# Preparing the first chunk of the second layer inside the first stage, and storing fewer doubled tap rows for the second image

**Profiler page.** How to read it: one execution, slowest core, us unless ns; L and a number is a source line. 1 busy time by engine, 2 the same in 40 slices (tenths; PEclk the granted TensorE clock), 3 DMA queues, 4 the chain that set the end, 5 groups by cost and what they waited for, 6 DMA issues and landing times.

```text
span 2567.3 us, 29348 instructions
## 1 busy us (share of the span) xinstructions
PE 2321.2 (90%) x10316; PEld 1911.7 (74%) x10316; DVE 1560.4 (61%) x3126; ACT 1231.5 (48%) x2393; POOL 694.2 (27%) x629
## 2 busy tenths in 40 slices
PE   7999998889873789999999999999999999998960
PEld 5888886777752668888888888888888888886850
DVE  4113125345534678988889988889883224556664
ACT  5444442333321455656555656556652224445664
POOL 0000003322323135554555545555530000000000
PEclk9999998889985889999999999999999999998985
DMA  7999999999998579998889999999983121116679
GB/s 252 288 285 271 303 265 319 332 328 315 341 295 320 211 250 348 337 326 325 315 322 346 328 322 330 310 333 346 325 296 111 45 74 40 43 54 233 238 263 391
DMA packets 328012, 691.68 MB, mean 269 GB/s; under 512 B 20664, under 2 KB 170040, under 8 KB 321464
## 3 DMA queue, kind: packets, MB, share of 16 engines
q1 hardware_dynamic: 223160, 310.50, 38.3%
q0 software_dynamic: 86272, 320.58, 35.1%
q10 hardware_dynamic: 18432, 58.73, 5.7%
HBM read 443.38 MB, written 246.35 MB: 269 GB/s over the span
## 4 chain that ended last, share of the span: by engine, by line
PE 76%; DMA 13%; DVE 4%; SPq 3%; ACT 2%; issue 1%; POOL 0%; ACTq 0%; DVEq 0%; POOLq 0%
PE bank L138 21%; PE bank L140 21%; PE bank L139 21%; DMA vwide<-vb 7%; PE bank L1235 4%; PE bank L1237 3%; PE bank L1236 3%; DMA xin<-in_x 2%; DMA xt<-x 1%; PE bank L1259 1%; SPq L362 1%; DVE z L1181 1%; DMA xb<-x 1%; DMA stage<-in_wl 1%; SPq L372 1%
## 5 line engine op out<-in xcount | busy, mean ns | idle before, releaser
L546 POOL DMA_INDIRECT g<-vwide,tbl x576 | 665.9, 1156 | 855.2 <-DVE a L862 417.4
L138 PE MATMUL bank<-x1h,wlh 128*128 128x512 f32 x1536 | 603.5, 393 | 2.9 <-DVE x1l L1068 2.9
L140 PE MATMUL bank<-x1h,wll 128*128 128x512 f32 x1536 | 600.5, 391 | 0.0
L139 PE MATMUL bank<-x1l,wlh 128*128 128x512 f32 x1536 | 600.2, 391 | 0.0
L878 DVE SCALAR_TENSOR_TENSOR a<-g,tbl,a 128x256 f32<-128x256 f32 x1258 | 538.3, 476 | 38.3 <-DMA g<-vwide,tbl 38.2
L573 ACT ACTIVATE g<-g,tbl 128x256 f32<-128x256 f32 x972 | 409.7, 499 | 185.4 <-DMA g<-vwide,tbl 178.4
L138 PEld LDWEIGHTS bank<-x1h,wlh 128*128 128x128 f32 x1536 | 289.2, 188 | 63.8 <-issue 3.3
L140 PEld LDWEIGHTS bank<-x1h,wll 128*128 128x128 f32 x1536 | 289.0, 188 | 62.1
L139 PEld LDWEIGHTS bank<-x1l,wlh 128*128 128x128 f32 x1536 | 289.3, 188 | 60.8
L1235 PE MATMUL bank<-w2h,o1h 128*128 128x512 f32 (+1 forms) x640 | 249.5, 390 | 66.0 <-ACT vb L626 66.0
L626 ACT ACTIVATE vb<-bank 128x512 f32<-128x512 f32 (+1 forms) x320 | 166.7, 556 | 286.7 <-DMA vwide<-vb 196.5
(11 more groups left out here) (142 smaller groups left out, 3138.5 us busy)
## 6 DMA issues: line engine op xcount, KB each, us to landing
vwide<-vb SPq DMA_DIRECT2D x128, 1152.0 KB, 12.5
xin<-in_x SPq DMA_DIRECT2D x64, 512.0 KB, 9.6
xf<-in_x SPq DMA_DIRECT2D x32, 1024.0 KB, 7.1
x<-xf ACTq DMA_DIRECT2D x32, 1024.0 KB, 6.6
out<-z SPq DMA_DIRECT2D x128, 256.0 KB, 4.8
xb<-x SPq DMA_DIRECT2D x38, 512.0 KB, 4.8
t<-ts ACTq DMA_DIRECT2D x64, 256.0 KB, 5.2
tb<-t POOLq DMA_DIRECT2D x16, 1024.0 KB, 5.2
```

The costliest lines, as they stand in the source:

```text
L138: nc.tensor.matmul(out, wh, xh, start=first, stop=False)
L139: nc.tensor.matmul(out, wh, xl, start=False, stop=False)
L140: return nc.tensor.matmul(out, wl, xh, start=False, stop=last)
L546: pool.indirect_dma_start(slot[:].rearrange("p a c -> p (a c)"), None, d["vwide"][img], bass.IndirectOffsetOnAxis(ap=at[:, i, tap(u), 0:1] ...
```

**Starting point.**

| | before |
|---|---|
| median of 3 runs | 2558.26 us (2552.52 to 2558.26) |
| the profiled execution | 2569.15 us, its span 2567.3 us |
| TensorE busy | 2321.2 us, 90% of the span |
| VectorE busy | 1560.4 us, 61% |
| ScalarE busy | 1231.5 us, 48% |
| GpSimd busy | 694.2 us, 27% |
| DMA | 691.68 MB, 269 GB/s over the span |

**Task.**

```python
# layer 0, x is (2, 1024, 64, 64); bn = batch norm with given statistics
out = relu(bn(conv1x1(x, w1)))                 # 1024 -> 256 channels
offset = conv3x3(out, w_off, b_off)            # 18 channels: dy, dx of 9 taps
# deform_conv3x3: at each pixel and tap, bilinear mix of 4 pixels at the shifted position, then w2
out = relu(bn(deform_conv3x3(out, offset, w2)))
x1 = relu(bn(conv1x1(out, w3)) + x)            # 256 -> 1024
# layer 1
t, p, g = Wt @ x1, Wp @ x1, Wg @ x1            # 1024 -> 512 channels, per pixel
att_k = sum over (c, h, w) of a_k * p**k * g   # k = 0, 1, 2, per image
y = sum over k of att_k * a_k * t**k
z = Wz @ y                                     # 512 -> 1024
result = normalize(z over the whole image) * gn_w + gn_b + x1
```

**Patch.** Image two stores seven taps doubled (`vwide`) and two singly (`vone`); a unit of those two makes two gathers per pixel group instead of one. The front stage gathers 36 units by step 15 instead of 45 by step 17, and the middle the rest, 18 a chunk. The sums of the first chunk are loaded in step 15, transposed in step 16 and expanded in steps 16 and 17, into banks and buffers of their own. In the middle the second half of a chunk's sums is transposed after q = 3 instead of q = 2, with what follows from it. The order in which w2 is loaded and split, and the engine that writes the padding rows, change too.

```diff
-WIDE = (TAPS, TAPS)
+WIDE = (TAPS, 7)
...
-ALONE = 5
+ALONE = 4
...
-            if s == 9 and point > 2 or 10 <= s <= 16 and point not in (0, 4) or s == 17 and point < 6:
+            if s == 9 and point > 2 or 10 <= s < 15 and point or s == 15 and point in (1, 3):
...
-    return [p for p in range(PAIRS) for e in [next(i for i, n in enumerate(ENDS) if n >= TAPS * p + TAPS)] if e + 2 == k]
+    return [p for p in range(PAIRS) for e in [next(i for i, n in enumerate(ENDS) if n >= TAPS * p + TAPS)] if e + (2 if e < len(F_ENDS) - 2 else 1) == k]
...
+    ACL0 = m.put("acl0", [128, TILES, CMID], at=STAGE_AT[2])
+    O2H0, O2L0 = (m.put(n, [128, KMID, NPX], f32r, at=R5 + at * KB) for n, at in (("o2h0", 5), ("o2l0", 20)))
...
+    def o2_tiles(n):
+        return (O2H, O2L) if n else (O2H0, O2L0)
+
+    def transpose_bank(n, k):
+        return BANK[5 + k] if n else BANK[k]
+
+    def expansion_bank(n, o):
+        return BANK[(0, 1, 5, 6)[o % 4]] if n else BANK[o % 2]
 
...
                 sp.dma_start(dst[:], d[src]).then_inc(bn_in, 16)
-            for k in range(KMID):
-                sp.dma_start(W2R[:, k, :], d["w2"][:, k, :]).then_inc(w2_in[k], 16)
+            for i in range(XR, 2 * XR):
+                load_x(i)
+            for j, (lo, hi) in enumerate(VGROUPS):
+                if j == 2:
+                    load_x(2 * XR)
+                sp.dma_start(W2R[:, :, lo:hi], d["w2"][:, :, lo:hi]).then_inc(w2_in[j], 16)
             for dst, src in ((WO, "woff"), (SEL, "sel")):
                 sp.dma_start(dst[:], d[src]).then_inc(wo_in, 16)
...
+            for s in range(ALLC + 1):
+                for i in range(max(4 * s + 2 * XR, 2 * XR + 1), 4 * s + 2 * XR + 3):
+                    if i < 4 * ALLC:
+                        load_x(i)
+                if s == 0:
+                    load_x(2 * XR + 3)
+                if s == ALLC - 1:
+                    for p in range(2):
+                        sp.wait_ge(ao_out, 16 * (p + 1))
+                        sp.dma_start(ACL0[:, 2 * p:2 * p + 2, :], d["acc"][p]).then_inc(acl0_in[p], 16)
+                    for w in range(2):
+                        stage(w)
+                if s == ALLC:
+                    for h in range(2):
+                        load_xf(0, h)
+                if s:
+                    for t in range(TILES):
+                        store_v(s - 1, t)
+                        if t == 0 and 4 * s + 2 * XR + 3 < 4 * ALLC:
+                            load_x(4 * s + 2 * XR + 3)
+                        if s == ALLC and t == 0:
+                            sp.wait_ge(tr_done, TILES)
+                            stage(2)
+                        if s == ALLC and t:
+                            stage(2 + t)
+                        if s == ALLC and t == 3:
+                            stage(6)
+                if s > 4 and s % 4 == 2:
+                    table((s - 6) // 4)
+
+
             def load_acl(p):
-                if p == 0:
+                if p == 2:
                     for b in range(2):
                         sp.wait_ge(vb_out[b], vb_count(TILES * ALLC, b))
                 sp.wait_ge(ao_out, 16 * (p + 1))
-                at_least(sp, tr_done, 2 * p)
+                sp.wait_ge(tr_done, 2 * p)
                 sp.dma_start(ACL[:], d["acc"][p]).then_inc(acl_in, 16)
 
-            for h in range(2):
-                load_xf(0, h)
-            load_acl(0)
-            for w in range(7, 9):
-                stage(w)
-            load_acl(1)
-            for w in range(9, 12):
+            for w in range(7, 12):
                 stage(w)
...
+            def o2(n):
+                if n == 0:
+
+                    act.wait_ge(yp_done, ALLC - 2)
+                if n == 1:
+                    act.wait_ge(op_done, ALLC)
+                act.wait_ge(tr_done, TILES * (n + 1))
+                for k in range(KMID):
+                    bank = transpose_bank(n, k)
+                    nc.scalar.activation(bank[:], bank[:], ACT.Relu, bias=BI2[:, k:k + 1], scale=SC2[:, k:k + 1]).then_inc(o2_done, 1)
+                at_least(act, w3_done, KIN * n)
+                for k in range(KMID):
+                    act.wait_ge(o2_done, KMID * n + k + 1)
+                    nc.scalar.activation(o2_tiles(n)[0][:, k, :], transpose_bank(n, k)[:], ACT.Copy).then_inc(o2h_done, 1)
+
...
                 if s == ALLC:
-                    for w in range(4):
+                    for w in range(2):
...
+                if s == ALLC:
+                    o2(0)
+                if s == 0:
+                    w2_high(0)
+                    w2_high(1)
...
+                if s == ALLC + 1:
+                    split_high(3)
...
+                if s >= ALLC:
+                    x1_pair(0, 2 * (s - ALLC))
...
+                if s >= ALLC:
+                    x1_pair(0, 2 * (s - ALLC) + 1)
+                if s == ALLC:
+                    split_high(2)
                 store_sums(7 * s + 6)
...
+                elif k == 0:
+                    act.wait_ge(w3_done, KIN)
+                    act.wait_ge(yp_done, ALLC)
+                    act.wait_ge(v_done, 5 * TILES * ALLC)
...
-            o2(0)
-            for k in range(KIN):
-                x1(0, k)
             for k in range(KIN):
                 x1_high(0, k)
             for h in range(2):
                 store_x1(0, h)
-            for w in range(6, 10):
+            for w in range(4, 10):
                 split_high(w)
             for c in range(ALLC):
                 n = c + 1
                 for q in range(10):
+                    if n < ALLC and q == 4:
+                        o2(n)
                     p_gather(c, q, True)
                     if q % 3 == 0 and KCP * c + q // 3:
...
-                    if n < ALLC and q == 3:
-                        o2(n)
...
+                    if n < ALLC and q == 5:
+                        o2_low(n)
...
-                    if n < ALLC and q == 4:
-                        o2_low(n)
...
-                if tile == 0:
-                    pe.wait_ge(w2l_done, KMID)
...
                     at_least(pe, v_ev, count - 3)
+                    if tile == 0:
+                        pe.wait_ge(w2l_done, j + 1)
...
+            def transposes(n, i):
+                if n == 0 and i == 0:
+                    pe.wait_ge(cst_in, 48)
+                    pe.wait_ge(o1_done, KMID * ALLC)
+                if n == 1 and i == 0:
+                    pe.wait_ge(off_done, ALLC)
+                if i == 0:
+                    at_least(pe, xr_done, KIN * n)
+                if i % 2 == 0 and n:
+                    pe.wait_ge(acl_in, 16 * (2 * n + i // 2 - 1))
+                elif i % 2 == 0:
+                    pe.wait_ge(acl0_in[i // 2], 16)
+                for k in range(KMID):
+                    tile = ACL[:, i % 2, 128 * k:128 * k + 128] if n else ACL0[:, i, 128 * k:128 * k + 128]
+                    last = nc.tensor.transpose(transpose_bank(n, k)[:, 128 * i:128 * i + 128], tile, IDENT[:])
+                last.then_inc(tr_done, 1)
+
+            def expand_pair(n, i):
+                high, low = o2_tiles(n)
+                if n == 0 and i == 0:
+                    pe.wait_ge(wl_done, 2)
+                if i == 0:
+                    pe.wait_ge(o2l_done, KMID * (n + 1))
+                if n == CHUNKS + 1 and i == 0:
+                    pe.wait_ge(coef_done, 1)
+                for o in (2 * i, 2 * i + 1):
+
+                    at_least(pe, xr_done, KIN * n + o - 3 if n else o - 1)
+                    for k in range(KMID):
+                        last = product(nc, expansion_bank(n, o)[:], W3H[:, k, 128 * o:128 * o + 128], W3L[:, k, 128 * o:128 * o + 128],
+                                       high[:, k, :], low[:, k, :], k == 0, k == KMID - 1)
+                    last.then_inc(w3_done, 1)
+
             for s in range(ALLC + 2):
                 if s < ALLC:
                     for q in range(4):
                         conv1(s, q)
                 if 1 <= s <= ALLC:
                     taps(s - 1, 0)
+                if s == ALLC:
+                    for i in range(TILES):
+                        transposes(0, i)
+                if 1 <= s <= ALLC:
                     taps(s - 1, 1)
                 if s >= 2:
                     offsets(s - 2)
+                if s >= ALLC:
+                    expand_pair(0, 2 * (s - ALLC))
                 if 1 <= s <= ALLC:
                     taps(s - 1, 2)
                 if s >= 2:
                     select(s - 2)
+                if s >= ALLC:
+                    expand_pair(0, 2 * (s - ALLC) + 1)
                 if 1 <= s <= ALLC:
                     taps(s - 1, 3)
 
 
-            def transposes(n, i):
...
-                        if q in (0, 2):
-                            transposes(n, q)
-                            transposes(n, q + 1)
+                        if q in (0, 3):
+                            for i in (2 * q // 3, 2 * q // 3 + 1):
```

(129 more changed lines are left out.)

13 lines of the change are left out of this document (4 added, 9 removed).

**Effect.** New time over old: 0.9743, so faster.

The changed kernel took 2499.35 us (median of four, 2480.86 to 2522.40) against 2556.91 us before: 58 us less; the ratio is 0.9743, 95% interval 0.9707 to 0.9780. The ratio is estimated from the fast runs alone, without the one of 2522.40 us, so it is not the quotient of the two medians (0.9775). The times of the changed kernel lie further apart than those of before (2552.52 to 2558.26). Its profiled execution is the fastest of them (2480.86 us, span 2478.7 us), and that of the kernel before (2569.15 us) was slower than the four others, so the two profiles show a gain of 89 us where the medians have 58.

What follows compares the result with a forecast made beforehand. TensorE waits for data in the front, where DMA engines are full, and is full afterwards, so only the front can give time back. 42 + 50 - 8 - 4 + 5 = 85 us; 2558 - 85 = 2473 us, range 2435 to 2525 us.

Steps and rivals of the forecast that it cites:

- Fewer packets: Front: 8192 fewer product-store packets (36 us) and nine gather units fewer (24 us), 60 us together, counted as 42 us saved.
- Hand-over: Front to middle: chunk 0 expanded in steps 16 and 17, first groups run while stores drain; about 50 of 59 us saved.
- The first chunk: Start of the middle: only two projection weights split beforehand instead of four, six follow in a row; about 8 us lost.
- The middle: Middle stage: gather lead shorter by nine units, later o2, 64 more gathers, DMA already at 0.90; some 4 us lost.
- The start: Start-up of the kernel: a gain of about 5 us.
- The other side: Middle: o2l waits in 15 chunks, 7 us each, and stage ring starving first chunk, 105 + 20 us; near 2600 us; slower 0.04.

**Why the prediction was right, and where its terms were not.**

The prediction was 2473 us in a range of 2435 to 2525 us, faster with a chance of 0.93; measured were 2499.35 us against 2556.91 us.

**The main cause.** The middle stage starts earlier: its first eviction came at 759.6 us in one execution of the changed kernel and at 785.6 us in another, instead of 862.2 us, and the middle gave 16 and 35 us of that back. Added one after the other, the parts brought this: gathering 36 units in the front instead of 45, 24 us; storing seven doubled taps instead of nine in image two, 24 us; the later transposes, 3 us; transposing and expanding chunk 0 within the last two steps, with the new order of the loads at the start, 25 us. The remaining 26 us are the difference between the two executions, and no cause was found for them.

In the whole time the first part alone was a loss: the kernel took 2622.75 us with it against 2570.95 us, because TensorE then waited about 4 us in every gathering chunk for the sums of the second pair of pixel groups to come back from memory. With seven doubled taps as well it took 2606.27 us. Transposing these sums one group later took the wait away: on another chip the kernel with the three parts took 2547.53 us against 2556.70 us. Preparing chunk 0 within the last steps, with the new order of the loads, brought 25 us more there (2522.76 us), most of the gain of 34 us on that chip. The later transposes are needed as much: with them alone put back, the changed kernel took 2563.53 us, only 7 us below the kernel before on that chip. The early preparation and the new order of the loads were not run apart, nor was the early preparation with 45 units still in the front.

**Fewer packets, 42 us.** The prediction priced 8192 store packets at 70 ns and 2304 gather packets at 167 ns, 60 us over 16 engines, and counted 42 by which the steps in front get shorter. From step 9 to step 16 the changed kernel took 45 us less than the one before in one execution (328.0 against 372.8 us) and 21 us less in another (351.4 us). The gathers brought nothing there: with their nine units alone taken out these steps took 376.5 us. Their 24 us appeared behind step 16, in the stretch that the prediction counted under the hand-over, so that 24 us were forecast and measured is luck. The stores brought 20 us in these steps in the kernel before with 36 units, and 26 to 49 us in the changed one, where 36 were priced. The 70 ns are the mean of a queue that also has larger packets; the trace of the kernel before shows 58 ns for those of 1 KB, which makes 30 us. Nor were the DMA engines full each time: their share in 400 to 700 us was 1.03 before, and 1.02 and 0.96 in the changed kernel, at 324, 345 and 321 GB/s. The Trainium skill, "DMA: Bandwidth & Descriptors", section "Bandwidth", gives about 358 GB/s to each of two cores that stream from memory at once. This kernel runs on one core, and it moved 397 GB/s in the last stage (2400 to 2478 us of the changed kernel), so the 345 of the front does not show a front at that limit.

**Hand-over, 50 us.** From the offsets' copy of step 16 to the first eviction of the middle the time fell from 102.1 to 51.2 and 51.9 us, 51 and 50 us, as forecast. The cause was only half right. With 36 front units alone the same stretch fell to 74.3 us already, 28 us, because no gathers stood in steps 16 and 17 any more: the last store drained in 13.04 us instead of 25.72 and the sums were read back in 5.74 instead of 8.89. Preparing chunk 0 early brought the other 20 us (71.7 to 51.9 us). In the kernel with the three parts a store of 9.21 us and a reading back of 6.97 us were left in the chain. That is what the early preparation took off it, and not the 25.72 and 8.89 us from which the prediction took the term.

**The first chunk, 8 us given back.** Of this little came: chunk 0 took 107.8 us before and 103.8 us after, though only two projection weights were split before it, and chunk 1 took 74.2 and 79.3. Together they took 1 us more than before (3 us in the second execution), and 4 and 6 us more than in the kernel with the three parts, which still splits four weights first.

**The middle, some 4 us given back.** This term was mis-sized. From the first eviction of chunk 0 to that of chunk 15, the first chunks included, the middle took 16 and 35 us more than before (1202.8 and 1221.5 against 1186.4 us), where 8 + 4 = 12 us had been counted. That is 4 and 23 us more than was counted. Up to the first eviction the kernel gained 103 us in the one execution and 77 in the other, where 42 + 50 + 5 = 97 were forecast. Both put the time above the forecast (by 26 us in the medians), and two profiles do not tell how much of it is due to each. The shorter lead of the gathers cost nothing, but only because the transposes moved. The prediction took both as costs that add, while the one pays for the other: without the later transposes the middle is 78 to 82 us longer in the traces. That the time stayed in the range although this was not seen is luck. What was left of the cost is from the two taps that image two stores singly. With nine taps wide the changed kernel's middle took 1188.7 us, about what it took before; with seven it took 1202.8 and 1221.5 us. So the narrower stores gave 24 to 50 us in the front, took 14 to 33 us in the middle, and moved the changed kernel's time by nothing that the intervals can tell (ratio 0.9768 with nine, 0.9743 and 0.9837 with seven).

How that price looks is seen in TensorE's timeline of the changed kernel (start us, us, line, op, tiles; in brackets the idle time before it):

```profile
1281.97 0.39 PE L139 MATMUL bank<-x1l,wlh 128*128 128x512 f32 x1
1282.62 0.49 PE L140 MATMUL bank<-x1h,wll 128*128 128x512 f32 x1 [0.26 <-issue]
1284.07 0.40 PE L138 MATMUL bank<-o2h,w3h 128*128 128x512 f32 x1 [0.96 <-issue]
1285.49 0.58 PE L139 MATMUL bank<-o2l,w3h 128*128 128x512 f32 x1 [1.03 <-issue]
1286.22 0.78 PE L140 MATMUL bank<-o2h,w3l 128*128 128x512 f32 x1
1287.66 0.58 PE L138 MATMUL bank<-o2h,w3h 128*128 128x512 f32 x1 [0.66 <-issue]
1288.39 0.58 PE L139 MATMUL bank<-o2l,w3h 128*128 128x512 f32 x1
1288.77 0.63 PE L140 MATMUL bank<-o2h,w3l 128*128 128x512 f32 x1
1289.20 0.63 PE L138 MATMUL bank<-o2h,w3h 128*128 128x512 f32 x1
```

Matmuls that otherwise start every 0.23 us start up to 1.5 us apart for some 6 us, waiting for nothing that is shown, and those after them are 0.43 us apart: the clock has gone from 2.4 to 1.2 GHz for a while (granted clock 0.74 in 1280 to 1290 us). The Trainium skill, "TensorE: Matmul & The Clock Gate", Part 1, says that too little activity lets the clock gate fall back to half rate; the trace agrees.

**The start, 5 us gained.** The copy of the first offsets came at 88.9 instead of 98.4 us, and of the next at 134.3 instead of 141.0: 7 us (5 us in the second execution).

**The other side.** The prediction's way to a slower kernel, TensorE waiting in each chunk with a price of about 7 us, is what the kernel before did with 36 front units alone, at 5 to 8 us a chunk. It waits there for the sums from memory (`acl`) before their transposes, and not for the low parts of the transposed ones (`o2l`). The later transposes, which the prediction took as part of that risk, are what prevents it.

**What to carry to other kernels.**

When work moves from one stage into the next, look at what its results are needed for there: nine gather units fewer in the front saved 24 us and cost 78 us, until one consumer was moved by one group (5.4 us of matmuls), after which that cost was gone (middle of 1188.7 us against 1186.4, with nine taps wide). A consumer whose data comes through memory wants its place in the order chosen by that latency, not by the group in which it fits.

Count what a change in a data layout costs the reader as well as what it saves the writer: storing two taps once instead of twice was worth 24 to 50 us to the writer and took 14 to 33 us back from the reader. And read a term of a few tens of us from more than one profile: two executions of the changed kernel differ by 26 us in the front and by 19 us in the middle, and the first pair of profiles shows a gain of 89 us where the medians have 58.

**What the runs showed of the hardware that was not expected.**

TensorE paused in bursts without a wait in the middle stage of every kernel that fetched two taps of image two in two halves, and of no other. Idle time put down to "issue" before matmuls of the middle was 8.5 and 19.6 us in the two profiles of the change, 4.4 us with its transposes put back, and 20.6 and 11.4 us in the kernel before with three parts and with two; there was none in the three profiles without such units. The bursts lie only in the chunks that gather image two (6 to 13). What connects a gather to TensorE's issue was not found. One candidate is the loading of TensorE's own instructions: queue q8 moved 81 packets of 16 KB, one about every 29 us in the middle. The Trainium skill, "Runtime: NRT & Kernel Launch", section "Instruction fetch mechanics", says that each engine streams its instructions in 16 KiB blocks of 256 by DMA; TensorE's 20632 instructions make 81 such blocks, and the trace agrees. But the bursts begin anywhere between 1 and 30 us after the start of such a packet, and most of these packets took about 1 us in all kernels, so the traces do not bear that cause out. It stays open.
